# Turning the loop over images at another point on three engines

### What is the reference?

```python
x = x + _L0_conv_ref(_gn(x), ...)   # wavelet (CDF 5/3, two levels), mixing, dense, GELU
x = x + _L1_conv_ref(_gn(x), ...)   # 16 x 16 lowest modes of rfft2, times weights, irfft2
x = x + _L2_conv_ref(_gn(x), ...)   # nearest of 512 codes for every pixel
x = x + _L3_conv_ref(_gn(x), ...)   # 3 x 3 convolution and bias

def _gn(v, G=32, eps=1e-5):
    B_, H_, W_, C_ = v.shape
    g = v.reshape(B_, H_, W_, G, C_ // G)
    m = jnp.mean(g, axis=(1, 2, 4), keepdims=True)
    s = jnp.var(g, axis=(1, 2, 4), keepdims=True)
    return ((g - m) / jnp.sqrt(s + eps)).reshape(v.shape)
```

### What was edited?

TensorE's and ScalarE's `image(b, last)` is cut in two at barrier 4, in front of the quantiser: `first(b)` holds what comes before it and `second(b, last)` the rest. VectorE's is cut behind the statistics of layer 1, inside the image DFT phase. The first half of image 0 stands ahead of the loop, the loop holds `second(b)` and then `first(b + 1)`, and the second half of the last image stands behind it. The code is as long as before and so is the number of turns taken, six. GpSimd and SyncE are left as they are. ScalarE's square root becomes a helper shared by all layers, with one semaphore increment (`past`) more.

```diff
@@ TensorE
-            def image(b, last):
+            def first(b):
                 def turn_bands(g):
...
                     layer1_rows(m)
                 barrier(pe, b, 4)
 
+            def second(b, last):
+
                 stats(b, 2)
...
                 barrier(pe, b + 1, 0)
 
+            first(0)
             if B > 1:
                 with pe.Fori(0, B - 1) as b:
-                    image(b, False)
-            image(B - 1, True)
+                    second(b, False)
+                    first(b + 1)
+            second(B - 1, True)
@@ ScalarE
+            def root(b, layer):
+                act.wait_ge(s_st, st_base(b, layer) + 6)
+                past(act)
+                act.activation(sd, var, ACT.Sqrt).then_inc(s_st, 1)
...
-            def image(b, last):
-                def stats(layer):
-                    base = st_base(b, layer)
-                    act.wait_ge(s_st, base + 6)
-                    act.activation(sd, var, ACT.Sqrt).then_inc(s_st, 1)
+            def first(b):
...
                 barrier(act, b, 4)
 
-                stats(2)
+            def second(b, last):
+
+                root(b, 2)
                 act.wait_ge(s_st, st_base(b, 2) + NST)
...
+            first(0)
             if B > 1:
                 with act.Fori(0, B - 1) as b:
-                    image(b, False)
-            image(B - 1, True)
+                    second(b, False)
+                    first(b + 1)
+            second(B - 1, True)
```

More of the change, by code:

```diff
@@ L920, in halves_of @@
                 if a is not None:
-                    act.wait_ge(s_st, st_base(a, 0) + 6)
-                    past(act)
-                    act.activation(sd, var, ACT.Sqrt).then_inc(s_st, 1)
+                    root(a, 0)
             halves_of(0, None)
             barrier(act, 0, 0)
-            def image(b, last):
-                def stats(layer):
-                    base = st_base(b, layer)
-                    act.wait_ge(s_st, base + 6)
-                    act.activation(sd, var, ACT.Sqrt).then_inc(s_st, 1)
+            def first(b):
                 act.wait_ge(s_st, st_base(b, 0) + NST)
@@ L1006, in image @@
                     if g == 2:
-                        stats(1)
+                        root(b, 1)
                 act.wait_ge(s_om, b * 8 + 4)
@@ L1058, in image @@
                 barrier(act, b, 5)
-                stats(3)
+                root(b, 3)
                 act.wait_ge(s_st, st_base(b, 3) + NST)
```

### What does the profiler show before the change?

How to read it: one execution, slowest core, us unless ns; L and a number is a source line. 1 busy time by engine, 2 the same in 40 slices (tenths; PEclk the granted TensorE clock), 3 DMA queues, 4 the chain that set the end, 5 groups by cost and what they waited for, 6 DMA issues and landing times. The chain is left out here.

```text
span 8420.9 us, 210816 instructions
## 1 busy us (share of the span) xinstructions
PE 7655.7 (91%) x65872; PEld 4001.3 (48%) x65872; DVE 7156.1 (85%) x15691; ACT 5682.9 (67%) x9634; POOL 3289.4 (39%) x2964
## 2 busy tenths in 40 slices
PE   3789998899989999899989999899998899988999
PEld 2543456434563345633456334563355533555334
DVE  7779897798878988799877998779987799887984
ACT  3659747696467964679546895468945599455982
POOL 5414453144432444324433344423444244541430
PEclk6889999899999999899998999999999899998999
DMA  7100161002610035100451005410053100630002
GB/s 193 58 27 2 47 168 37 22 2 67 165 38 5 2 86 145 41 2 2 102 130 41 2 2 120 114 39 2 2 139 97 37 2 8 149 85 32 1 6 76
DMA packets 1039417, 483.06 MB, mean 57 GB/s; under 512 B 738944, under 2 KB 1004384, under 8 KB 1028192
## 3 DMA queue, kind: packets, MB, share of 16 engines
q1 hardware_dynamic: 1038432, 470.73, 21.2%
HBM read 295.29 MB, written 175.37 MB: 56 GB/s over the span
## 5 line engine op out<-in xcount | busy, mean ns | idle before, releaser
L768 PE MATMUL PS<-score_hi,R 64*128 64x512 f16 x8192 | 1576.4, 383 | 3.1 <-DVE negsharp L1440 3.0
L1440 DVE CUSTOM_DVE_ANT_0 R<-PS,SCR 128x512 f32<-128x512 f32 x2048 | 1320.6, 685 | 11.4 <-PE PS L768 6.1
L1040 ACT ACTIVATE SCR<-SCR,negsharp 128x512 fp8e4<-128x512 f32 x2048 | 1329.2, 710 | 0.0
L1040 ACT ACTIVATE SCR<-R,negsharp 128x512 fp8e4<-128x512 f32 x2048 | 1328.7, 710 | 0.1
L1440 DVE CUSTOM_DVE_ANT_0 SCR<-PS,SCR 128x512 f32<-128x512 f32 x2048 | 1320.4, 685 | 6.0 <-PE PS L768 3.2
L1588 POOL TENSOR_TENSOR R<-X,tiny 128x1024 f16<-128x1024 f32 x240 | 455.0, 1896 | 2173.7 <-PE PS L768 2173.7
L899 ACT ACTIVATE R<-PS 128x512 f32<-128x512 f32 x512 | 305.9, 598 | 1234.8 <-PE PS L528 1207.7
L494 PE MATMUL PS<-R,conv_hi 128*128 128x512 f16 x3072 | 1017.0, 385 | 48.5 <-POOL R L1539 48.5
L1102 DVE BATCH_NORM_STATS2 bnst<-X 128x6 f32<-128x512 f32 x1536 | 999.6, 685 | 13.7 <-ACT X L862 6.1
L798 PE MATMUL PS<-R,code_hi 128*64 128x512 fp8e4 x4096 | 827.1, 400 | 11.6 <-DVE X L1447 11.0
L768 PEld LDWEIGHTS PS<-score_hi,R 64*128 64x128 f16 x8192 | 397.4, 94 | 865.2 <-DVE negsharp L1440 416.2
(11 more groups left out here) (196 smaller groups left out, 16454.9 us busy)
## 6 DMA issues: line engine op xcount, KB each, us to landing
SCR<-x SPq DMA_DIRECT2D x450, 352.0 KB, 4.5
out<-R SPq DMA_DIRECT2D x256, 512.0 KB, 3.2
R<-mode_halves SPq DMA_DIRECT2D x48, 1024.0 KB, 4.8
row_bands<-SCR SPq DMA_DIRECT2D x120, 256.0 KB, 4.3
R<-row_bands SPq DMA_DIRECT2D x48, 512.0 KB, 6.2
SCR<-mode_halves SPq DMA_DIRECT2D x16, 1024.0 KB, 5.9
R<-x SPq DMA_DIRECT2D x30, 352.0 KB, 4.6
R<-modes SPq DMA_DIRECT2D x8, 1024.0 KB, 8.0
```

Source lines behind the costliest of these rows:

```text
L768: t = pe.matmul(bank(2 * (k % 3) + q), left[c % 2][rows, pix], table[rows, :], start=i == 0, stop=i == 2)
L1040: act.activation(OH[k % 3][t2].bitcast(F8), sharp[(2 * k + t2) % 16], ACT.Exp, bias=negsharp[:, k % 8, t2:t2 + 1], scale=-1.0, saturate=Fa ...
L1440: dve.tensor_tensor_reduce(sharp[(2 * k + t2) % 16], bank(2 * (k % 3) + t2), code_bias, -SHARP, FAR, ALU.add, ALU.min, negsharp[:, k % 8, ...
```

### What were the times without the change?

| what | value |
|---|---|
| median of 3 runs | 8434.53 us (8419.6 to 8437.65) |
| the profiled execution's own time | 8422.69 us |
| span of the profile | 8420.9 us |
| granted clock, mean | 0.939 |
| TensorE (PE) busy | 7655.7 us, 91% |
| VectorE (DVE) busy | 7156.1 us, 85% |
| ScalarE (ACT) busy | 5682.9 us, 67% |
| GpSimd (POOL) busy | 3289.4 us, 39% |
| TensorE idle before L574, the first product of an image, at the turns into images 1 to 4 | 9.7, 9.5, 9.1, 9.1 us |
| the same before the last image, without a turn | 5.7 us |

### Faster or slower?

New time over old: 0.997, so close to no change.

The changed kernel takes 8409.55 us (median of 7 runs, 8396.57 to 8410.61) against 8433.24 us before (7 runs, 8419.6 to 8437.65). The ratio is 0.997, with a 95% interval of 0.9958 to 0.9981: 24 us faster. The two profiled executions differ by as much, 8397.1 us against 8420.9 us in span.

What follows compares the result with a forecast made beforehand. No engine was taken as limited by its work: all five stand at a barrier and the first instructions behind it set the pace. 3.6 - 1.9 = 1.7 us per turn, six times, 10 us, gave 8424 us, range 8407 to 8438.

Steps and rivals of the forecast that it cites:

- The likeliest outcome: Whole kernel: a time within 0.2% of before, chance 0.57; faster by over 0.2% had 0.36, slower 0.07.
- a gain of up to 22 us: All six turns: if a turn is cheaper where fewer engines turn together, up to the whole 22 us is gained.
- The gain at the old place: Joint stage's end: TensorE's turn costs about 3.6 us on the path, six times, some 22 us, which the change removes.
- The price at the new place: Barrier ahead of the quantiser: TensorE has 2.26 us, its turn needs about 4.2 us, so comes 1.9 us too late.
- ScalarE's and VectorE's turns are hidden: New places: ScalarE has 4.16 us until its square root; VectorE's turn falls into a 3.80 us gap and costs nothing.
- only TensorE's turn is on the path: Joint stage's end: ScalarE, VectorE and the transfers all follow TensorE, so only its turn, about 3.6 us, counts.
- The step that was left out: ScalarE's added semaphore increment between wait and square root, layers 1 to 3: the prediction has no term for it.
- the sum of the steps is the time: Whole kernel: 3.6 - 1.9 = 1.7 us per turn, six times, gives 10 us, 0.12%.

### Why was the prediction right in its range, and wrong in its sum?

**The total.** 8424 us was forecast with a range of 8407 to 8438 us, and 8409.55 us was measured, inside the range near its lower end. The likeliest outcome was named as no change beyond 0.2%, with 0.36 for faster; it was faster, by 0.3%. The 10 us forecast were less than half of the 24 us measured. That the time lies in the range is luck. The prediction's own way to a gain of up to 22 us was a turn that costs less at the new place, and the turns cost 11.9 us there; the time came down by a term that the prediction does not have.

**The gain at the old place.** About 22 us were forecast for TensorE's turn behind the joint stage. TensorE's idle time ahead of an image's first product fell from 67.8 to 45.0 us: 22.8 us. This step was right. A turn costs TensorE some 4 us: it started 4.6 us behind VectorE's last instruction with a turn and 0.6 us without one. By the Trainium skill ("Runtime: NRT & Kernel Launch", Instruction fetch mechanics), a taken branch to instructions outside the fetched pages makes the engine wait for a fetch. The trace agrees that the engine waits at a turn; that it waits for a fetch no run here shows.

**The price at the new place.** Forecast was 1.9 us per turn at the barrier in front of the quantiser, 11.4 us in all, as a turn of about 4.2 us has only 2.3 us there, mostly VectorE's aggregate, to hide behind. The idle time there rose by 11.9 us. Right, too.

**ScalarE's and VectorE's turns are hidden.** Right at the new places: with those two moved and TensorE left, TensorE's idle time ahead of the statistics' products was 79.2 us against 78.4 us before, and that ahead of the fold, which VectorE's turn could have delayed, is 7.0 us both without the change and with it. But the sentence that only TensorE's turn is on the path at the old one was incomplete: it holds only as long as TensorE turns there. With TensorE's loop moved alone, the kernel took 8435.59 us against 8427.01 us before, since ScalarE's turn came to light behind it and the mixing of bands lasted 14 us longer. So ScalarE's loop has to be moved with TensorE's; whether VectorE's has to go with them was not run.

**The step that was left out: the square root's helper.** The diff added one semaphore increment between ScalarE's wait and its square root, and the prediction put it at nothing without a reason. With it the table load of 1.28 us runs behind the wait at layer 3's statistics, and VectorE's waits for the square roots grow by 11.6 us. With the increment taken out again the changed kernel took 8392.91 us, 0.9961 of the time before instead of 0.997 (the intervals overlap: 0.9947 to 0.9975 and 0.9958 to 0.9981). The kernel before with the increment alone took 8429.93 us against 8427.01 us: the same 11.6 us of waiting, of which the total shows only 3 us. The Trainium skill gives about 1283 ns for a table load ("ScalarE: Activation LUTs", What ACT_TABLE_LOAD costs); this trace's loads take 1283 ns.

**The step that failed: that the sum of the steps is the time.** With the table load counted, the steps give -22.8 + 11.9 + 11.6 = +0.7 us, which is no gain at all. The main cause of the 24 us is the granted clock: TensorE's products spend less time at 1.2 GHz. In the two profiled executions, whose spans differ by 23.8 us, the same 65872 products keep TensorE busy for 7628.9 us instead of 7655.7 us, 26.8 us less, while its idle time grows by 3.0 us. Most of it lies between layer 1's statistics and layer 2's, where the same instructions take 917.0 us over eight images instead of 938.3 us. In the profiled execution of before, the image DFT and mixing of modes ran at a granted clock of 0.50 throughout in two images and lasted 40 us; after the change that happened in none, and the part lasted 34 to 37 us. Over repeated runs the mean granted clock was 0.9413 with the change and 0.9387 and 0.9379 in two sets of runs without it. This mean also counts time in which TensorE waits, so it supports the sign and not the size. By the Trainium skill ("TensorE: Matmul & The Clock Gate", Terms), the penalty of a throttled time is that time multiplied by the share of the clock withheld, here half. The trace agrees: the fold's four products took 3.64 us at half clock and 1.90 us at full.

That the clock can move without any turn being moved is shown by a pair of kernels that keep the turns where the change put them and only add work of VectorE, its result unused, before each next image. With 1.9 us added the kernel took 8457.23 us (1.0035 of before), and with 3.8 us added 8430.27 us (1.0003). The first had six images of eight with the whole part at 1.2 GHz, and from layer 1's statistics to layer 2's took 940.5 us; the second took 920.9 us there, with as much idle time ahead of the images as before the change. So the length of the idle time does not decide it. That the moments at which the stages start decide it fits all of this, and is argued, not shown. And a kernel that left TensorE's turn in its old place and moved only ScalarE's and VectorE's was 17 us faster than before (8410.18 us), with no step on the path changed and the mean clock up from 0.9379 to 0.9406. The same page of the Trainium skill (Part 1) says that the number of matmuls at the low clock differs between runs of one kernel. The runs agree in that the mean clock of the kernel before differs, from 0.935 to 0.943 over 23 runs. The times spread over 14 us (the change, 8396.57 to 8410.61 us) and 21 us (21 runs of before, 8415.13 to 8436.24 us); the medians with and without the added 1.9 us are 48 us apart.

**What stays open.** The runs show that the clock is worth tens of microseconds (over seven kernels with the same products TensorE's busy time went from 26.8 us less to 7.8 us more than before), and that adding 1.9 us per image is enough to change it. They don't show a rule by which one could have said beforehand that this change falls well. Nor is it shown whether the two images at low clock in the profiled execution of before are their usual number, as one execution of each kernel was traced.

### What carries over to other kernels?

Put a loop's turn where the engine has slack of some 4 us behind a barrier, and look at the turns of the engines that follow it, or the next one comes to light (here ScalarE's). Keep nothing, not even a semaphore increment, between ScalarE's wait and an activation that needs another table, so that the load runs ahead of the wait. When a change of 0.3% is to be explained, sum the idle times on the path, and set TensorE's busy time for the same products beside them. A difference in busy time with the same products is the clock's; compare the granted clock over repeated runs before it is credited to the change.

### What was not expected of the hardware?

- The response to added unused work of VectorE was not monotone: 0, 1.9 and 3.8 us ahead of each of seven images gave 0.997, 1.0035 and 1.0003 of the time before.
- The image DFT and mixing of modes, with TensorE busy for about three quarters of the time (25.11 of 33.00 us in one window), had lengths of 32 to 35 us at a granted clock of 0.65 to 0.71, 36 to 37 us at 0.59, and 38 to 40 us at 0.50, with the same instructions.
- The turn of a loop over a long body costs TensorE 4 us at one place (4.6 against 0.6 us) and, where VectorE's aggregate covers its first 1.9 us, 1.6 us at another.
